# Rearranged loads and sums in the first layer, and another order of shift, exponential, maximum and eviction in the first attention group

## What was changed

In layer 0 the second context piece is loaded ahead of the linear weights, and the gate weights come turned from the host, behind the third piece. The router is multiplied with the weights as they are; the squares are made on GpSimd, summed over the gate dimension by a matmul with ones, and the inverse norm is applied to the router when it is copied out of PSUM. TensorE runs 30 filler matmuls ahead of the first four means. GpSimd rounds five pieces early instead of four, and sets the bias pairs later. In the attention a step of group 0 is weighed 17 turns after its scores, of group 1 18 turns and so on to 21 from group 4. Until turn 20, VectorE subtracts the shift before it takes the turn's maximum, and ScalarE takes the exponential before it evicts. The value folds go in four parts instead of two, taken over six turns.

```diff
 SHIFT_LAG, EXP_LAG = STEPS + 2, STEPS + 3
-WEIGH_LAGS = [STEPS + 5, STEPS + 6, STEPS + 7, STEPS + 8]
+WEIGH_LAGS = [STEPS + 4, STEPS + 5, STEPS + 6, STEPS + 7, STEPS + 8]
+SHIFT_FIRST_UNTIL = STEPS + 8
...
     def start(self, sp):
         sp.dma_start(self.x[:], self.src["x"]).then_inc(self.x_loaded, 16)
         self.context_piece(sp, 0)
-        sp.dma_start(self.w12T, self.src["w12T"]).then_inc(self.l0_loaded, 16)
+        self.context_piece(sp, 1)
     def go_on(self, sp):
         src = self.src
-        for i in range(1, PIECES):
+        sp.dma_start(self.w12T, src["w12T"]).then_inc(self.l0_loaded, 16)
+        sp.dma_start(self.bias, src["b"]).then_inc(self.l0_loaded, 16)
+        for i in range(2, PIECES):
             self.context_piece(sp, i)
-            if i == 1:
-                sp.dma_start(self.bias, src["b"]).then_inc(self.l0_loaded, 16)
-                sp.dma_start(self.wg[:], src["wg0"]).then_inc(self.r_loaded, 16)
+            if i == 2:
+                sp.dma_start(self.wgT[:], src["wgT0"]).then_inc(self.r_loaded, 16)
                 sp.dma_start(self.w_redT, src["w_redT"]).then_inc(self.r_loaded, 16)
...
-LOW_EARLY = 4
+LOW_EARLY = 5
-SPLITS = [3, 4, 5, "piece", 6, 7, "piece", "piece", "piece"]
+SPLITS = [3, 4, 5, "pairs", 6, 7, "piece", "piece", "piece"]
... on_gpsimd of layer 0
         for i in range(LOW_EARLY):
             split_piece(i)
-        set_pairs()
+            if i == 0:
+                pool.wait_ge(first.r_loaded, 32)
+                nc.gpsimd.tensor_tensor(sq[:], wgT[:], wgT[:], ALU.mult).then_inc(squared, 1)
... on_scalar of layer 0, in the loop over the pieces
-            if i == 3:
-                act.wait_ge(squared, 1)
-                nc.scalar.activation(norm[:], norm[:], ACT.Sqrt).then_inc(norm_rooted, 1)
+            if i == PIECES - 3:
+                act.wait_ge(router_done, 1)
+                nc.scalar.activation(norms[:], router_ps[:, E:2 * E], ACT.Sqrt).then_inc(norms_rooted, 1)
... on_tensor of layer 0
+        keep_warm(nc, up_ps[0], ones16, 30)
         pe.wait_ge(scaled_w2, 1)
-        for i in range(1, PIECES - 4):
-            pe.wait_ge(ctxT_loaded[i], 16)
-            add_mean(i - 1)
-            keep_warm(nc, up_ps[0], ones16, 14)
-        add_mean(PIECES - 5)
-        pe.wait_ge(wgn_ready, 1)
-        nc.tensor.transpose(b2_ps[0:GATE_DIM, 256:256 + E], wgn[:], ident[0:E, 0:E]).then_inc(wgn_turned, 1)
-        keep_warm(nc, up_ps[0], ones16, 14)
-        pe.wait_ge(wgnT_ready, 1)
-        nc.tensor.matmul(router_ps[:, 0:E], first.w_redT, wgnT[:], start=True, stop=True).then_inc(router_done, 1)
-        add_mean(PIECES - 4)
-        keep_warm(nc, up_ps[0], ones16, 12)
-        add_mean(PIECES - 3)
-        keep_warm(nc, up_ps[0], ones16, 6)
-        add_mean(PIECES - 2)
-        add_mean(PIECES - 1).then_inc(linear_done, 1)
+        for i in range(4):
+            add_mean(i)
+        pe.wait_ge(squared, 1)
+        nc.tensor.matmul(router_ps[:, 0:E], first.w_redT, wgT[:], start=True, stop=True)
+        nc.tensor.matmul(router_ps[:, E:2 * E], ones[0:GATE_DIM, :], sq[:], start=True, stop=True).then_inc(router_done, 1)
+        add_mean(4)
+        keep_warm(nc, up_ps[0], ones16, 4)
+        add_mean(5)
+        keep_warm(nc, up_ps[0], ones16, 10)
+        add_mean(6)
+        add_mean(7).then_inc(linear_done, 1)
... on_vector of layer 0: the gate weights' norm, scaling and copy between the sums go; behind the sums
+        dve.wait_ge(norms_rooted, 1)
+        link(nc.vector.tensor_scalar(norms[:], norms[:], 1e-4, None, ALU.max))
+        nc.vector.reciprocal(inverse_norms[:], norms[:]).then_inc(norms_inverted, 1)
         def take_router():
-            dve.wait_ge(router_done, 1)
-            nc.vector.tensor_copy(router[:], router_ps[:, 0:E]).then_inc(router_ready, 1)
+            dve.wait_ge(norms_inverted, 1)
+            nc.vector.tensor_tensor(router[:], router_ps[:, 0:E], inverse_norms[:], ALU.mult).then_inc(router_ready, 1)
... attention
-    FOLD_AT = {STEPS + 1: 0, STEPS + 3: 1}
+    FOLD_AT = {STEPS + 1: [(0, 0), (0, 1)], STEPS + 3: [(1, 0)], STEPS + 4: [(1, 1)]}
+    TAKE_FOLD_AT = {STEPS + 2: (0, 0), STEPS + 3: (0, 1), STEPS + 5: (1, 0), STEPS + 6: (1, 1)}
... on_scalar
         for t in range(TURNS):
+            r = t - EXP_LAG
+            if 0 <= r and t < SHIFT_FIRST_UNTIL:
+                raise_step(r)
             (eviction of turn t)
-            if t - 1 in FOLD_AT:
-                take_folded(FOLD_AT[t - 1])
-            r = t - EXP_LAG
-            if 0 <= r < TOTAL:
+            if t in TAKE_FOLD_AT:
+                take_folded(*TAKE_FOLD_AT[t])
+            if t >= SHIFT_FIRST_UNTIL and r < TOTAL:
                 raise_step(r)
... on_vector
+            b = t - SHIFT_LAG
+            if 0 <= b and t < SHIFT_FIRST_UNTIL:
+                subtract_shift(b)
             (maximum of turn t)
-            b = t - SHIFT_LAG
-            if 0 <= b < TOTAL:
+            if t >= SHIFT_FIRST_UNTIL and b < TOTAL:
                 subtract_shift(b)
```

More of the change, by code:

```diff
@@ L290, in __init__ @@
         aw.wv, aw.wo = in_ring(PAIRS * D), in_ring(PAIRS * D)
-        self.wg, self.b2 = sb("wg0", [E, GATE_DIM]), sb("b2", [E, D])
+        self.wgT, self.b2 = sb("wgT0", [GATE_DIM, E]), sb("b2", [E, D])
         self.b1 = aw.biases[:, 0:E * FC]
@@ L358, in layer0 @@
     ctxT, ctxT_loaded = first.ctxT, first.ctxT_loaded
-    wg, b1, b2 = first.wg, first.b1, first.b2
+    wgT, b1, b2 = first.wgT, first.b1, first.b2
     sem = lambda n: ctx.enter_context(nc.semaphore(n))
@@ L374, in layer0 @@
     xT0, xT1 = spare(1), spare(2)
-    sq, norm, wgn, wgnT = small(GATE_DIM, E), small(1, E), small(GATE_DIM, E), small(E, GATE_DIM)
+    sq, norms, inverse_norms = small(E, GATE_DIM), small(E), small(E)
     router, top, ex, score, base = small(E), small(1), small(E), small(1), small(E)
@@ L383, in layer0 @@
     dve_chain, linear_done = sem("l0_dve_chain"), sem("linear_done")
-    squared, norm_rooted, wgn_ready, wgn_turned, wgnT_ready = sem("squared"), sem("norm_rooted"), sem("wgn_ready"), sem("wgn_turned"), sem("wgnT_ready")
+    squared, norms_rooted, norms_inverted = sem("squared"), sem("norms_rooted"), sem("norms_inverted")
     router_done, router_ready, logits_done, shifted, exped = sem("router_done"), sem("router_ready"), sem("logits_done"), sem("shifted"), sem("exped")
@@ L401, in set_pairs @@
             pool.wait_ge(pairs_cleared, 2)
-            pool.wait_ge(ctxT_low, LOW_EARLY)
+            pool.wait_ge(up_rests, 3)
             pool.wait_ge(first.aw.biases_loaded, 16)
@@ L434, in on_gpsimd @@
                 split_piece(next(pieces))
+            elif what == "pairs":
+                set_pairs()
             else:
@@ L727, in on_tensor, with fold_values @@
     def on_tensor(pe):
-        def fold_values(half):
+        def fold_values(half, i):
             if half:
-                pe.wait_ge(fold_taken, 2)
+                pe.wait_ge(fold_taken, i + 1)
             for pair in range(4 * half, 4 * half + 4):
[L732 to L736, removed]
+                at = (head_rows(i), pair_cols(2 * pair))
+                done = nc.tensor.matmul(fold_ps[i][:, pair % 4 * D:(pair % 4 + 1) * D], aw.wv[at], aw.wo[at], start=True, stop=True)
+            done.then_inc(folded_values[i], 1)
         def multiply(third):
@@ L893, in on_tensor @@
                     pe.wait_ge(aw.values_loaded, 32)
-                    fold_values(FOLD_AT[t])
+                    for half, i in FOLD_AT[t]:
+                        fold_values(half, i)
             for g in groups_out(t, "turn"):
@@ L970, in take_high, with take_folded @@
             last.then_inc(q_high, 1)
[L972 to L977, removed]
+        def take_folded(half, i):
+            act.wait_ge(folded_values[i], half + 1)
+            heads = slice(half * 8 * D, (half + 1) * 8 * D)
+            nc.scalar.activation(ops.value_out[:, heads].rearrange("p (n two d) -> p n two d", two=2, d=D)[:, :, i, :],
+                                 fold_ps[i].rearrange("p (n d) -> p n d", d=D), ACT.Copy).then_inc(fold_taken, 1)
         def take_product(third):
@@ L1488, in lay_out @@
         "w12T": np.concatenate([L0_xattn_W[:, :D].T, L0_xattn_W[:, D:].T], 1), "b": L0_xattn_b[None],
-        "w_redT": L0_ffn_w_red.T, "wg0": L0_ffn_wg, "up0": by_load(up(L0_ffn_w1), parts),
+        "w_redT": L0_ffn_w_red.T, "wgT0": L0_ffn_wg.T, "up0": by_load(up(L0_ffn_w1), parts),
         "biases": np.concatenate([L0_ffn_b1.reshape(E, FC, P).transpose(2, 0, 1).reshape(P, -1), bias_by_pair(L1_xattn_bq),
```

## The program it belongs to

```python
def _L0_xattn_ref(x1, x2, W, b):          # x1 = layernorm(x), x2 = context (1, 6404, 128)
    part1 = einsum('bld,ed->ble', x1, W[:, :128])
    part2 = einsum('bld,ed->be', x2, W[:, 128:]) / x2.shape[1]
    return part1 + part2[:, None, :] + b

def _L0_ffn_ref(x, w_red, wg, w1, b1, w2, b2):      # 8 experts, 16 gate dimensions
    wg_n = wg / maximum(norm(wg, axis=1, keepdims=True), 0.0001)
    gates = softmax((x @ w_red) @ wg_n.T)
    h = gelu(einsum('td,edf->etf', x, w1) + b1[:, None, :])
    y = einsum('etf,efd->etd', h, w2) + b2[:, None, :]
    return y[argmax(gates)] * max(gates)

def _L1_xattn_ref(q, k, v, ...):           # 16 heads of 64, keys and values from the context
    attn = softmax(Q @ K.T / 8)
    return (attn @ V) @ Wo.T

x = x + _L0_xattn_ref(layernorm(x), ctx, ...)
x = x + _L0_ffn_ref(layernorm(x), ...)
x = x + _L1_xattn_ref(layernorm(x), ctx, ...)
x = x + _L1_ffn_ref(layernorm(x), ...)      # a shared and 8 routed gated experts
```

## Where the time went without the edit

| | |
|---|---|
| median of 3 | 362.25 us (362.06 to 362.85) |
| profiled execution, time | 361.27 us |
| profiled execution, span of the slowest core | 359.1 us |
| spans of the 8 cores | 357.6 to 359.1 us |
| granted TensorE clock | 1.000, one core 0.995 |
| PE / DVE / ACT / POOL busy, share of the span | 96% / 85% / 73% / 71% |

### One profiled run, no edit

How to read it: one execution, slowest core, us unless ns; L and a number is a source line. 1 busy time by engine, 2 the same in 40 slices (tenths; PEclk the granted TensorE clock), 3 DMA queues, 4 the chain that set the end, 5 groups by cost and what they waited for, 6 DMA issues and landing times.

```text
span 359.1 us, 10629 instructions; the slowest of 8 cores (357.6 to 359.1 us)
## 1 busy us (share of the span) xinstructions
PE 345.8 (96%) x4531; PEld 324.9 (90%) x4531; DVE 303.5 (85%) x426; ACT 263.1 (73%) x357; POOL 253.6 (71%) x171
## 2 busy tenths in 40 slices
PE   1999999989999999999999999999999999999997
PEld 1999899779998999899999999999999999899896
DVE  4752699888999999999899989898989889994586
ACT  2646799887778777878787777777868785895353
POOL 2739895067677767888788788766766776989590
PEclk9999999999999999999999999999999999999999
DMA  6999902500000000000000000000000005920000
GB/s 174 320 334 318 322 13 74 191 3 2 0 2 3 2 2 2 2 3 2 2 2 2 2 3 2 2 3 2 0 2 2 2 2 183 317 92 3 2 2 9
DMA packets 5440, 21.56 MB, mean 60 GB/s; under 512 B 889, under 2 KB 1426, under 8 KB 5010
## 3 DMA queue, kind: packets, MB, share of 16 engines
q1 hardware_dynamic: 5394, 20.89, 18.1%
HBM read 20.83 MB, written 0.07 MB: 58 GB/s over the span
## 4 chain that ended last, share of the span: by engine, by line
PE 86%; ACT 3%; DVE 3%; POOL 3%; issue 2%; DMA 1%; SPq 0%; DVEq 0%; ACTq 0%
PE psum L801 11%; PE psum L827 11%; PE psum L805 11%; PE psum L802 11%; PE psum L829 11%; PE psum L828 11%; POOL score_ring L1034 3%; PE psum L148 2%; PE psum L528 2%; ACT score_ring L930 2%; DMA score_ring<-in_b 1%; PE psum L1296 1%; PE psum L1300 1%; PE psum L1297 1%; DVE running_max L1097 1%
## 5 line engine op out<-in xcount | busy, mean ns | idle before, releaser
L1034 POOL TENSOR_TENSOR score_ring<-score_ring 128x1024 f16<-128x1024 f32 (+1 forms) x100 | 185.9, 1864 | 75.8 <-ACT score_ring L940 75.6
L827 PE MATMUL psum<-ctx_h,score_ring 128*128 128x129 f16 x816 | 143.2, 221 | 1.4 <-POOL score_ring L1034 1.3
L829 PE MATMUL psum<-ctx_h,score_ring 128*128 128x129 f16 x816 | 143.2, 219 | 0.0
L828 PE MATMUL psum<-ctx_l,score_ring 128*128 128x128 f16 x816 | 143.1, 218 | 0.0
L1139 DVE TENSOR_TENSOR score_ring<-score_ring,psum 128x1024 f32<-128x1024 f32 (+1 forms) x104 | 123.0, 1191 | 0.5 <-PE psum L843 0.5
L930 ACT ACTIVATE score_ring<-psum 128x1024 f32<-128x1024 f32 (+1 forms) x91 | 91.7, 1008 | 39.3 <-issue 24.4
L940 ACT ACTIVATE score_ring<-score_ring 128x1024 f32<-128x1024 f32 (+1 forms) x104 | 107.3, 1037 | 15.7 <-DVE score_ring L1139 14.7
L801 PE MATMUL psum<-region 128*128 128x256 f16 x408 | 111.3, 273 | 0.8 <-DVE running_max L1097 0.8
L805 PE MATMUL psum<-region 128*128 128x256 f16 x408 | 111.2, 273 | 0.1
L802 PE MATMUL psum<-region 128*128 128x256 f16 x408 | 111.2, 273 | 0.0
L1097 DVE TENSOR_TENSOR running_max<-psum,running_max 128x1024 f32<-128x1024 f32 x77 | 94.1, 1222 | 17.9 <-ACT score_ring L930 16.4
(11 more groups left out here) (191 smaller groups left out, 387.1 us busy)
## 6 DMA issues: line engine op xcount, KB each, us to landing
score_ring<-in_ctxT SPq DMA_DIRECT2D x6, 448.0 KB, 7.1
ctx_raw<-in_up SPq DMA_DIRECT2D x1, 2304.0 KB, 11.2
region<-in_gate SPq DMA_DIRECT2D x1, 2304.0 KB, 12.6
region<-in_down SPq DMA_DIRECT2D x1, 2304.0 KB, 17.9
score_ring<-in_up SPq DMA_DIRECT2D x4, 512.0 KB, 14.1
score_ring<-in_down SPq DMA_DIRECT2D x4, 512.0 KB, 14.7
ctx_raw<-in_ctx_tiles SPq DMA_DIRECT2D x5, 384.0 KB, 18.1
ctx_raw<-in_ctx_tiles SPq DMA_DIRECT2D x3, 448.0 KB, 17.6
```

Of the source, the lines that this page charges most:

```text
L827: nc.tensor.matmul(out, high(t)[:, p], ops.ctx_h[:, tile, 0:AUG], start=begin, stop=False, skip_group_check=True)
L828: nc.tensor.matmul(out[:, 0:D], high(t)[:, p], ops.ctx_l[:, tile, :], start=False, stop=False, skip_group_check=True)
L829: last = nc.tensor.matmul(out, low(t)[:, p], ops.ctx_h[:, tile, 0:AUG], start=False, stop=end, skip_group_check=True)
L1034: nc.gpsimd.tensor_tensor(low(t)[:, 0:w], slot(t)[:, 0:w], high(t)[:, 0:w], ALU.subtract).then_inc(rest_done, 1)
```

## Expected

TensorE was taken to bound the kernel, in layer 0's start and from the first group's turns to the end. 362.25 - 0.9 (first layer) - 1.2 (first group) = 360.15 us; predicted 360.2 us, range 358.9 to 361.5.

## Timing with the edit

Change in run time: +1.8%.

The changed kernel took 368.75 us (median of 4, 368.09 to 369.06), the kernel before 362.23 us (median of 4): ratio 1.0184, 95% interval [1.0167, 1.0201]. It is slower by 6.5 us. In the profiled execution of the changed kernel (368.85 us) the spans of the cores are 364.1 to 367.1 us.

A forecast was written before the change was run, and what follows sets the result against it.

The forecast's parts named there:

- TensorE's early slack: First group's turns: one weighing step, 1.36 us of TensorE, moves into it; from there TensorE is the limit until the end.
- the first exponential can start early: First group's turns: shift and exponential first let ScalarE's first exponential, at 71.22 us before, start about 2 us earlier.
- The strongest rival named: Attention: shift ahead of each maximum frees score banks late, TensorE waits, both gains go, 363.4 us; slower had chance 0.05.
- The gain of 1.2 us in the first group: First group's turns: gain from earlier exponential and weighing, allowing for 0.2 to 0.3 us of waiting in a later turn.
- 0.9 us gained: Layer 0's start: TensorE's chain from 9.2 us ends at 19.1 us, where it ended at 20.05 us before.
- the 1.9 that VectorE alone would allow: Layer 0's start: the gain if only VectorE's removed wait for the turned router weights (1.99 us) counted.
- The last term: Layer 0's start: 2.1 us for what remains of TensorE's chain after linear part, fillers, four means and router.
- the whole gain: Layer 0's start: its 0.9 us was subtracted in full from the kernel's time, as the later work keeps its order.

## Looking back

### Why the prediction was wrong

The prediction was 360.2 us (358.9 to 361.5) and faster; the kernel took 368.75 us against 362.23, ratio 1.0184.

**The cause of the measured outcome.** Group 0 is weighed 17 turns after its scores instead of 18. That leaves too little time for the chain scores, eviction, exponential, low part. In turn t TensorE makes the scores of step t and then weighs step t - 17. From turn 21 on, ScalarE evicts the scores of a turn before it takes that turn's exponential, and GpSimd makes the low part from the exponential. So the weighing of turn t + 1 waits for the eviction of turn t's scores (0.92 us from start to start), the exponential (1.12) and the low part (1.90, and 0.14 for the hand-over): 4.1 us, in which TensorE has only one weighing and one step of scores to do, 2.67 us. It stands for 1.5 us, and the next scores stand behind the weighing in its queue, which delays the next eviction. The round is weighing and scores (2.83 us, 87.87 to 90.70) plus 4.17 us (to 94.87), 7.00 us for two turns instead of 5.33. From the eviction of turn 21 to that of turn 29 the kernel before took 104.44 - 83.20 = 21.24 us, the changed one 111.37 - 83.78 = 27.59 us: 6.35 us lost, nearly the whole outcome of 6.5. With the lags of before put back into the changed kernel the ratio was 0.9987 [0.9961, 1.0014]. With the new lags alone in the kernel before it was 1.0338 [1.0297, 1.0380]; of these 12.2 us, 10.4 are shown by the cores with a granted clock of 1.000.

**The step that failed.** The prediction moved one weighing of 1.36 us into TensorE's early slack and said that from there on TensorE is the limit until the end. It had shown that the first exponential can start early, but did not follow a step round the loop in the turns after the first ones. The pieces could be read in the trace of the kernel before, where the eviction takes 1.03 us, the exponential 1.05 and the low part 1.90. The whole loop, from one weighing to the one that depends on it, is 7.00 us, and two turns of 2.67 us give it 5.33. A lag of 18 gives the loop one more turn: 7.00 us over three turns is 2.33 a turn, under TensorE's 2.67, while over two it is 3.50. In the kernel before, a low part was indeed ready 1.1 us before its weighing.

**Why it did not show at once.** Until turn 20 the new order takes the exponential ahead of the turn's eviction. It then doesn't wait for the scores of its own turn, and the loop has a turn more. In the changed kernel the evictions of turns 18 to 21 are 2.67 us apart (75.78, 78.44, 81.11 and 83.78 us). At turn 21 the order goes back, at a lag that stays 17 up to turn 29. With the new order kept until turn 27, at the same lag, the kernel took 362.11 us, and turns 21 to 29 took 21.23 us.

**The strongest rival named, wrong too.** The prediction saw danger in score banks held by a maximum that comes behind the 1.2 us shift, and gave 363.4 us for it. TensorE's waits for the running maximum went from 0.8 to 0.5 us. The right question was about the other end of the chain, the low part.

**The gain of 1.2 us in the first group was oversized, also without the loop.** At the eviction of turn 21 the changed kernel was 0.58 us behind (83.78 and 83.20) with one weighing of 1.36 us more done: 0.78 us ahead, of which 0.59 come from the first layer (19.48 against 20.07). About 0.2 us remain for the order, quarters and the earlier weighing, where 1.2 had been forecast. The new order and the fold quarters with the old lags gained 0.25 us on core 1 from the end of the first layer's sums to turn 78. With the lag of 17 and the order kept until turn 27, that stretch was 0.86 us longer than before. So no kernel that ran shows a gain from the earlier weighing.

The Trainium skill (Perfetto Trace Analysis, section Identifying the Most-Contended Engine) says that the busy share of matmuls is a poor measure of how near TensorE is to its limit, and that the arithmetic rate reached and the busy share of weight loads should be used. The traces bear this out only weakly. Over the whole span both shares fell alike, matmuls from 96% to 94% and weight loads from 90% to 88%. From 90 to 110 us, where TensorE stood before many weighings, matmuls were shown busy for 16.1 of 20 us (19.9 before) and weight loads for 14.3 (18.5 before), which is a somewhat larger fall.

**The first layer, right in kind.** The estimate was TensorE's chain with its slow start, 0.9 us gained rather than the 1.9 that VectorE alone would allow. TensorE started at 9.44 us (9.2 forecast), and 30 fillers took 3.17 us (3.2). The sums ended 0.6 us earlier on core 1, and 0.65 to 0.75 us over the traces (four with the new first layer, two with the old). The last term was set otherwise than forecast: TensorE waited 0.44 us for VectorE's last sums, and these for the last context pieces, landed at 17.6 us. The prediction carried the whole gain to the end of the kernel, because the later work keeps its order. That step missed too: from turn 78 to the end every core with the new first layer took 125.20 us or more, against 124.64 to 124.78 on 15 of 16 cores with the old one, so only about 0.2 us are left at the end. Why is open.

### What to carry to other kernels

When a stage of a software pipeline is brought forward, add up the whole loop (here scores, eviction, exponential, low part, weighing, next scores: 7.00 us) and divide it by the turns that the lag leaves; if that is more than the busiest engine's turn, the loop sets the pace, however much slack the first turns showed. A special order that is used for the first turns alone must last as long as the lag that needs it. An earlier start of one step moves work into slack only once, while a lag that is too short costs again in every turn in which the loop sets the pace: 0.8 us a turn in the changed kernel (6.35 us in eight turns) and 0.9 with the lags alone (10.7 us in the twelve turns from 17 to 29: 42.60 against 31.90 us).

### What the runs showed of the hardware

The granted clock reads 1.00 in the kernel before from 8 to 20 us, but its filler matmuls of 128 columns start 106 ns apart up to about 16 us (14 in 1.49 us) and 56 ns apart from 18 us (12 in 0.67 us). The first is the pace of 1.2 GHz, the second nearly that of 2.4 GHz, and TensorE had been busy since 8.02 us. The granted clock as read here does not show the slow level. The Trainium skill (TensorE: Matmul & The Clock Gate, section What you observe) has the same two spacings, 107 and 56 ns. The batches of fillers on either side of 16.5 us, from the chain of waits of the kernel before:

```profile
14.72 1.49 PE psum L148 x14
...
16.64 0.89 PE psum L148 x14
```

A short fall of the granted clock costs time that is easily taken for an effect of a change. In the trace of the kernel before, core 5 has a mean clock of 0.995: it reads 0.83 from 40 to 50 us and 1.00 in the other stretches. From the end of the first layer's sums to turn 78 this core took 215.97 us, the other seven 214.31 to 214.33: 1.65 us more.

The low part, a two-input operation of GpSimd over 1024 columns, took 1.90 us in the attention. The Trainium skill (GPSIMD Engine Reference, section 3.1 on elementwise cycle accounting) measures about 2.6 cycles for an element of such an operation, by which 1024 columns at its 1.2 GHz are estimated at 2.2 us; the trace is 0.3 us shorter, and it decides. It was the longest single instruction of the loop.

The first layer is the same code in two of the traces (the kernel before, and it with the new lags), yet its sums ended between 18.24 and 20.53 us on their cores. A change of 0.6 us there is smaller than the difference between cores of one execution.
